# Probabilities of a graph attention put into block-diagonal form by small transfers instead of masked exponentials

## What was changed

ACT exponentiates a piece once, into a new tile `pw` without blocks. SP then copies it into `px`, by one transfer for each of four groups and three points: 10 partitions of 430 numbers each. The layout of `px` becomes three planes of 430 columns, and PE reads 3 x 10 columns of it with a stride. The zeros of `px` are written once, ahead, by a transfer from the zeroed second half of `qbd`; the copies into that half wait for it. The late loads of weights move from SP's queue to ACT's, and the load of the up weights stands behind the last piece's transfers on SP. Two scratch outputs move from `px` to `hm` and `hn`.

```diff
+PX_DMA = 16 * 4 * PB
...
+        pw = sb("pw", [P, 2 * NC])
...
+        junk = [t[:, 0:N // 2].bitcast(BF16) for t in (hm, hn)]
...
+            def block_probabilities(g):
+
+                sp.wait_ge(spread_ready, g + 1)
+                if g >= 2:
+                    sp.wait_ge(h_ready, 3 * (g - 1))
+                for h in range(4):
+                    for p in range(PB):
+                        p0 = 32 * h + p * K
+                        sp.dma_start(view(px, p0, K, ((g % 2) * PB + p) * NC, [[1, NC]]),
+                                     view(pw, p0, K, (g % 2) * NC, [[1, NC]])).then_inc(px_ready[g % 2], 16)
+
+            sp.wait_ge(pads_set, 11)
+            sp.wait_ge(weights_ready, 2 * M)
+            sp.wait_ge(late_weights_ready, 2 * M)
+            sp.dma_start(px[:, :], qbd[:, BLOCKS * P:].bitcast(F32)).then_inc(px_cleared, 16)
+            sp.wait_ge(px_cleared, 16)
+            for t in range(LAST_STEP + 1):
+                if piece_at(t - 2) is not None:
+                    block_probabilities(piece_at(t - 2))
             sp.wait_ge(s_ready, STEPS)
             sp.dma_start(up_sb, up).then_inc(ld_up, 16)
...
                 act.wait_ge(logit_ready, g + 1)
                 if g >= 2:
-                    act.wait_ge(h_ready, 3 * (g - 1))
-                o = CONST_AT["off"][0]
-                for j in range(PB):
-                    act.activation(view(px, 0, P, (g % 2) * COLS + j * K, [[SLOT, BLOCKS], [1, K]]),
-                                   view(pn, 0, P, 0, [[K, BLOCKS], [1, K]]), ACT.Exp,
-                                   bias=cst[:, o + j:o + j + 1]).then_inc(spread_ready, 1)
+                    act.wait_ge(px_ready[g % 2], PX_DMA * (g // 2))
+                act.activation(pw[:, (g % 2) * NC:(g % 2 + 1) * NC], pn[:], ACT.Exp).then_inc(spread_ready, 1)
...
                 if j == 0:
-                    pe.wait_ge(spread_ready, 3 * (g + 1))
+                    pe.wait_ge(px_ready[g % 2], PX_DMA * (g // 2 + 1))
...
-                    a = (g % 2) * COLS + (t0 + t) * SLOT
-                    last = mm(z_ps[p0:p0 + oc, t * PB * K:(t + 1) * PB * K], w, px[:, a:a + PB * K],
+                    a = (g % 2) * PB * NC + (t0 + t) * K
+                    last = mm(z_ps[p0:p0 + oc, t * PB * K:(t + 1) * PB * K], w,
+                              view(px, 0, P, a, [[NC, PB], [1, K]]),
                               start=True, stop=True)
```

More of the change, by code:

```diff
@@ L191, in perceiver_layer @@
         px_halves = px[:, :].bitcast(BF16)
-        src2, *junk = (px_halves[:, i * N:(i + 1) * N] for i in range(3))
+        src2 = px_halves[:, 0:N]
+        junk = [t[:, 0:N // 2].bitcast(BF16) for t in (hm, hn)]
         junk_sign = [gs[:, 0:256].bitcast(BF16), gs[:, 256:512].bitcast(BF16)]
@@ L307, in perceiver_layer @@
         part0_ready = sem("part0_ready")
+        px_ready = [sem("px_even_ready"), sem("px_odd_ready")]
+        px_cleared = sem("px_cleared")
         v_ready = sem("v_ready")
@@ L531, in sorted_features, with late_loads @@
                                ACT.Copy).then_inc(fs_ready, 1)
+            def late_loads():
+                act.wait_ge(gathered, 2 * B)
+                act.dma_start(fuse_sb, fuse).then_inc(ld_late, 16)
+                act.dma_start(moe1_sb, moe1).then_inc(ld_late, 16)
+                act.dma_start(moe2_sb, moe2).then_inc(ld_late, 16)
+                act.dma_start(moe3_sb, moe3).then_inc(ld_late, 16)
+                act.wait_ge(sorted_ready, 2 * B)
+                for b in range(B):
+                    act.dma_start(xr[b * C:b * C + C, :], x[:, b, :]).then_inc(ld_x_rows, 16)
             def centre_part(lb):
@@ L544, in front @@
                 wait_windows(act, g)
+                if g == 1:
+                    act.wait_ge(px_cleared, 16)
                 if g >= 2:
@@ L632, in _ @@
                     exps(last)
+                if feats == 2 * B - 1:
+                    late_loads()
                 if third is not None and not urgent:
@@ L944, in front @@
                 wait_windows(dve, g)
+                if g == 1:
+                    dve.wait_ge(px_cleared, 16)
                 if g >= 2:
@@ L954, in logits @@
                 if g >= 1:
-                    dve.wait_ge(spread_ready, 3 * g)
+                    dve.wait_ge(spread_ready, g)
                 v.scalar_tensor_tensor(pn[:], sc[:, (g % 2) * NC:(g % 2) * NC + NC], SCALE, lr[:], ALU.mult,
```

## The program it belongs to

```python
x16 = x.astype(float16).astype(float32)          # (B*N, k=10, 4*2*C)
qh = x16.reshape(B * N, k, nheads, headdim)      # headdim 32
scores = einsum("bihd,bjhd->bhij", qh, qh) / sqrt(headdim)
attn = softmax(scores, axis=-1)
out = einsum("bhij,bjhd->bihd", attn, qh).reshape(B * N, k, total)
fused = out @ W_lin.T + b_lin
```

## Where the time went without the edit

| what | value |
|---|---|
| time, median of 3 | 396.4 us |
| span of the profiled execution | 395.5 us |
| busy: PE / DVE / ACT / POOL | 288.8 / 280.5 / 149.2 / 86.6 us |
| mean granted TensorE clock | 0.872 |
| block products, L1416, 1376 matmuls | 74.1 us |
| three exponentials a piece, L581, 48 instructions | 27.9 us, 645 ns each |
| ACT's idle time ahead of them | 10.0 us |
| issues of transfers on SP, 0 to 7.6 us | 0.32 to 0.60 us each |
| share of PE in the chain that ended last | 36% |

### Its profile

The page is one execution under the profiler, slowest core; times in us unless marked ns, Lnnn a source line. Parts: engine busy times, 40 slices in busy tenths (PEclk is TensorE's granted clock), DMA queues, the critical chain, the costliest instruction groups (busy, mean ns, idle before and its releaser), DMA issues. The chain is left out here.

```text
span 395.5 us, 8348 instructions
## 1 busy us (share of the span) xinstructions
PE 288.8 (73%) x3436; PEld 179.1 (45%) x3436; DVE 280.5 (71%) x689; ACT 149.2 (38%) x243; POOL 86.6 (22%) x69
## 2 busy tenths in 40 slices
PE   0201875376778886978886879999999862999873
PEld 0200334132555554555554666778677510534230
DVE  5988995948757768757688758898858764458134
ACT  1000462555238875339874237665443100010000
POOL 9400933231132420133310133311000001000010
PEclk9999999558569999599999889999999555699967
DMA  7400000000000000000000063000340240000000
GB/s 219 184 0 0 0 2 2 0 2 0 2 3 2 2 2 2 2 2 5 2 2 0 3 254 115 2 2 2 93 169 2 86 173 0 0 2 0 0 0 14
DMA packets 2418, 13.35 MB, mean 34 GB/s; under 512 B 710, under 2 KB 902, under 8 KB 1740
## 3 DMA queue, kind: packets, MB, share of 16 engines
q1 hardware_dynamic: 2380, 12.82, 8.9%
HBM read 12.69 MB, written 0.13 MB: 32 GB/s over the span
## 5 line engine op out<-in xcount | busy, mean ns | idle before, releaser
L1416 PE MATMUL z_ps<-px,vt 128*32 128x30 f32 (+1 forms) x1376 | 74.1, 213 | 9.8 <-ACT hs L597 5.1
L1416 PEld LDWEIGHTS z_ps<-px,vt 128*32 128x32 f32 (+1 forms) x1376 | 68.9, 130 | 26.8 <-issue 17.0
L906 DVE STREAM_TRANSPOSE vt<-v_ps 128x512 f32<-128x512 f32 (+1 forms) x72 | 44.2, 644 | 16.6 <-PE v_ps L1392 16.3
L1392 PE MATMUL v_ps<-qc,wv 128*128 128x512 f16 (+1 forms) x216 | 52.7, 374 | 3.9 <-DVE vt L906 3.0
L457 POOL TENSOR_TENSOR md<-mx,cst 128x430 f32<-128x430 f32 x16 | 19.4, 1213 | 119.3 <-DVE mx L919 119.3
L547 ACT ACTIVATE qbd<-qc 32x1376 f16<-32x1376 f16 x32 | 43.1, 1347 | 5.8 <-DVE qc L934 5.2
L597 ACT ACTIVATE hs<-z_ps 32x480 f32<-32x480 f32 (+3 forms) x48 | 25.0, 522 | 52.6 <-PE z_ps L1416 52.3
L367 POOL TENSOR_TENSOR qc<-fs,f 128x1290 f16<-128x1290 f32 x12 | 34.8, 2899 | 27.0 <-ACT fs L530 27.0
L581 ACT ACTIVATE px<-pn,cst 128x430 f32<-128x430 f32 x48 | 27.9, 645 | 10.0 <-DVE pn L956 9.8
L947 DVE COPY qbd<-qc 32x1376 f16<-32x1376 f16 x32 | 27.6, 863 | 1.2
L917 DVE SCALAR_TENSOR_TENSOR sc<-s_ps,cst,sc 128x430 f32<-128x430 f32 x32 | 21.3, 665 | 9.5 <-ACT sc L557 8.8
(11 more groups left out here) (274 smaller groups left out, 426.3 us busy)
## 6 DMA issues: line engine op xcount, KB each, us to landing
gate_sb<-in_gate SPq DMA_DIRECT2D x1, 2496.0 KB, 8.8
qbd<-in_up SPq DMA_DIRECT2D x1, 2496.0 KB, 9.4
vt<-in_ffn2a SPq DMA_DIRECT2D x1, 2304.0 KB, 8.4
oh<-in_fuse SPq DMA_DIRECT2D x1, 1792.0 KB, 6.9
oh<-in_moe SPq DMA_DIRECT2D x1, 1024.0 KB, 9.5
upgate_sb<-in_upgate SPq DMA_DIRECT2D x1, 512.0 KB, 3.6
cst<-in_consts SPq DMA_DIRECT2D x1, 417.0 KB, 4.0
oh<-in_moe SPq DMA_DIRECT2D x1, 320.0 KB, 7.9
```

Of the source, the lines that this page charges most:

```text
L906: v.transpose(view(vt, 0, P, at, [[oc, n], [1, SLOT]]), v_ps[:, (c % 2) * 512:(c % 2) * 512 + n * SLOT]).then_inc(vt_ready, 1)
L1392: last = mm(v_ps[:, (c % 2) * 512:(c % 2) * 512 + n * SLOT], wv[:, w:w + P], qc[:, o:o + n * SLOT], start=part == 0, stop=part == 2)
L1416: last = mm(z_ps[p0:p0 + oc, t * PB * K:(t + 1) * PB * K], w, px[:, a:a + PB * K], start=True, stop=True)
```

## Timing with the edit

The kernel now needs 25.6% more time.

The kernel took 497.2 us (median of 4 runs, 496.87 to 502.45) against 396.4 us before; the ratio is 1.256, with an interval of 1.250 to 1.262. The forecast of "slower" held; the forecast of 436 us, with a range to 460, did not: the loss is 100 us, not 40.

What follows compares the result with a forecast made beforehand. It took PE waiting in turn for ACT and DVE (first layer) and nearly always busy PE (second) as limits. Losses of 23 + 14 us, and some 3 us for shorter last steps, make 40 us: 436 us, range 418 to 460.

Steps and rivals of the forecast that it cites:

- slower: Whole kernel: the change makes it lose time, 436 us predicted; chance 0.95, against 0.03 faster and 0.02 the same.
- a new loop: From one ACT exponential to the next: 12.8 us against 9.5 in the first layer, 14.4 against 12.0 in the second.
- the removed exponentials bring next to nothing: Two exponentials a piece, 1.2 us each, stand in gaps of ACT's work, so dropping them brings almost nothing.
- Where the loop bites: Seven first-layer steps lose 3.3 us each and six second-layer steps 2.4 us each: 23 + 14 us.
- The two steps that make new features: These two steps were claimed long enough to hide the longer way through the transfers.
- PE's and ACT's part of the loop: From the start of PE's block product to ACT's exponential: 4.3 us in the first layer, 5.9 in the second.
- The length of an issue: On SP's queue: one issue takes 0.43 us, its neighbour follows at 0.47, so twelve take 5.6 us.
- its landing of 2.3 us: After the last transfer's issue on SP: the data land 2.3 us later, as one short store did.
- issues of 0.64 us: Alternative length of SP's transfer issues, which would make the loss 65 us instead of 40.
- The up weights and the clearing: Clearing the blocks of `px` and loading the up weights later have slack; no size was given.

## Review

### Why the prediction was wrong in its size

**The main cause of the loss** is a new loop: ACT's exponential, twelve transfers issued one after the other on SP, their landing, PE's block product, ACT's emptying of it, and the next exponential. In 13 of 15 steps it is longer than the old step. The chain shows it in order, PE waited 81.5 us for the transfers, and with the transfers alone taken back (three masked exponentials again, all else of the change kept) the kernel took 398.1 us against 397.3 us before.

**That the removed exponentials bring next to nothing** was not contradicted. ACT's busy time fell by 19 us; before the change the exponentials stood in gaps of ACT, and PE read their result 3 to 4 us after they ended. No run takes them away without the transfers, so their worth was not measured by itself.

**Where the loop bites** held. The forecast named seven steps of the first layer and six of the second, and the trace has thirteen waits. The two steps that make new features hide it and became 2.2 us shorter together, which was not foreseen; what made them shorter is not shown.

**PE's and ACT's part of the loop, at the full clock,** was near. From block product to exponential the forecast took 4.3 us in the first layer and 5.9 in the second; with products that nobody reads in PE's waits, to hold the clock, most steps had 3.7 and 5.9 to 6.1.

**The length of an issue was mis-sized.** This is the first step that failed. The forecast took twelve issues at 0.47 us with their gap, from one load of 128 rows that followed others. The issues of these ten-row copies in SBUF took 0.706 us, 0.75 from one to the next. Only eleven such intervals lie before the start of the last issue, from which the landing counts, so the forecast had one interval (0.5 us) too many; its landing of 2.3 us was 2.0. From the start of the exponential to the landed data were 0.57 + 11 x 0.75 + 2.0 = 10.8 us instead of 8.5: 2.3 us a step, 30 us in 13 steps. The two small errors hid 0.8 us a step of the 3.1 by which the issues alone were longer. With a tenth of the bytes an issue stayed at 0.706 us and the kernel took 494.9 us; with 16 rows it fell to 0.59 us and the kernel took 484.9 us. With half of the issues the kernel took 422.9 us. What in a ten-row copy makes its issue longer than that load's stays open.

The forecast did state issues of 0.64 us as a case, at 65 us of loss. The trace of before had issues of 0.32 to 0.60 us among its first loads, and the neighbour of the load that was read, 0.47 us behind it, took 0.86:

```profile
230.94 0.86 SPq L397 DMA_DIRECT2D oh<-in_moe  x1
```

None of them was a copy of ten rows within SBUF, so one row of 0.43 us could not stand for twelve of these. The range ended at 460 us, below even the forecast's own case of 65 us, and it left out the next term.

**The clock was left out.** This is the second step that failed. The forecast priced PE's wait as idle time only. Behind the waits of 4.8 to 7.4 us the first block product ran at a granted clock of 0.50 (once 0.54), that is 1.2 GHz, in all thirteen steps. In a second-layer step it took 3.62 us instead of 2.05, and the product of `project` behind it 2.67 us instead of 1.40. Both stand before ACT's next exponential, so they are paid in each of the thirteen steps. With 24 products of 512 columns that nobody reads put into each of these waits, the granted clock was 1.00 where the trace was read, and the kernel took 469.1 us instead of 497.2: at least 28 us. The Trainium skill, page "TensorE: Matmul & The Clock Gate", section "Part 1: The HAM clock gate", says that a gate sets this clock by how busy PE has lately been, with the same two levels; by that rule a longer wait also costs the work behind it, and this trace agrees (3.62 us at 0.50 behind a wait of 6.5 us, 2.05 us at 1.00 where the wait was filled).

**The sum again,** with what was measured: 40 us forecast, 30 more for the longer issues, 28 for the clock: 98 of the 100 us. The first two are 70 us, and with unread products in the waits the loss was 72 us (469.1 against 397 us). That these agree so closely is in part luck: in that run the thirteen steps lost 77 us against before, and the two steps that make new features were 5.6 us shorter.

**The up weights and the clearing** had slack, as said: with both kept and the transfers gone at most 2 us were lost, and after the change nothing waits for either in the trace.

### What to carry to other kernels

Count small transfers by their issues, not by their bytes: here 0.75 us each on one queue, and 2 us from the start of the last issue to its landing. Let the range run from the shortest to the longest issue that the trace shows (here 0.32 to 0.86 us), above all where none of them has the shape of the new ones. When a detour is put between two engines, follow it once round: if the consumer's own output is waited for before the next round starts, every step in which the round is longer than the old step pays the difference. And where PE will wait for some microseconds in each step, price its next products at the low clock too: behind the waits here they took 3.62 us instead of 2.05.

### What the runs showed of the hardware that was not expected

- An SBUF-to-SBUF transfer of 10 rows held SP's queue for 0.706 us, whether a row had 1,720 or 172 bytes; one of 16 rows held it for 0.59 us.
- The clock's cost does not follow from one wait's length alone. With six issues, second-layer waits of 0.6 to 2.9 us were followed by a first product of 2.05 to 3.62 us, and of two first-layer waits of 2.19 us one was followed by 1.92 us and the other by 1.20. With twelve issues, second-layer waits of 5.1 to 7.4 us gave 3.62 us throughout.
- Single issues of the same copy were much longer than the rest: the longest of 192 took 1.74 us, the median 0.706.
- Filling a wait with work that nobody reads made the kernel 28 us faster than leaving it empty.
